# Scores and x evacuated one step later, and scaling with the residual done in one VectorE operation

## Chip, cores and metric

One core of one Trainium2 chip. The metric is the device time of one execution in microseconds (us); less is better.

## What is computed

For each of 16 batches of a graph with 1024 nodes and 256 features, `adj` holds 0 or 1. With 0 and 1 only, of the five relations of the reference one remains, and the time term is the same number for every edge. What is left of the reference is:

```python
e      = einsum('bid,bjd,d->bij', x, x, a_rel[0])      # scores
e      = leaky_relu(e + sum(cos(1 * time_w) * t_rel[0]), 0.2)
alpha  = softmax(where(adj == 1, e, -9e15), axis=-1)
out    = layernorm(x + einsum('bij,bjd->bid', alpha, x), axis=-1)
```

The kernel keeps a slow general path behind a flag; it doesn't run for these inputs.

## The kernel before

The 1024 rows of a batch are 8 tiles of 128 rows, so there are 128 tiles. All engines run one program written as steps: `step(q)` on each engine does that engine's share for tile `q` and for tiles some steps before and behind it. Steps -14 to 15 and the last 16 to 18 are written out; the steps between run in a hardware loop of 16 steps (two batches) an iteration. Nothing is scheduled by a tool: each engine works its own list in order, and engines wait for each other by semaphores (`until`, `until_all`).

The scores are symmetric, so only the blocks on and under one side of the diagonal are multiplied, in 12 groups of 2 to 4 blocks a batch, divided over 8 sets (`SETS`). Four of the eight sets have two groups. Fp32 operands are split in a high and a low part (`_hi`, `_lo`), and each product is three matmuls. Per step `q` the engines do this:

- TensorE: transposes the score blocks of tile `q+1` into `ps_sT` (`transpose_scores`, L797 and L798), on even steps transposes two tiles of `x` into `ps_x` (L822), multiplies probabilities by `x` for tile `q-1` into one of two halves of `ps_o` (`attend`, L832, 24 matmuls), then multiplies the scores of set `q+12` into one of two halves of `ps_scores` (`multiply_scores`, L812).
- ScalarE: rounds the probabilities of tile `q` to `pT_hi` (`raise_pT`, L436), takes the exponentials of tile `q+1` (L453, L455), on even steps copies `ps_x` to `xT_hi` and `ax_hi` (`raise_xT`, L442, L444), scales the output of tile `q-1` by the inverse sum (`scale_o`, L463), and takes the steep part of the scores of set `q+12` out of `ps_scores` (`steep_scores`, L472).
- VectorE: adds the mask for tile `q+1` (`mask_scores`, L583), makes `pT_lo` of tile `q` (`lower_pT`, L588), on even steps makes `xT_lo` and `ax_lo` (`lower_xT`, L594, L597), takes mean and variance of tile `q-2` (L630, L634), inverts the row sums of tile `q-1` (`invert`, L626), and finishes the scores of set `q+12` (`leaky_scores`, L610), which needs ScalarE's steep part of the same set. A few small operations for the batch (maximum, Newton steps for the norm, range checks) are spread between them.
- GpSimd: turns the adjacency of tile `q+3` to mask numbers (`convert`, L383), splits `x` of tile `q+7` (`split_x`, L389, L391), applies the norm for two or three tiles of the batch before in some steps (L402), and adds `x` to the scaled output of tile `q-1` (`add_x`, L396).
- SyncE's queue issues all large DMAs.

The loops over `q` and the order in a step are the code below; the line numbers are the profile's.

Of the kernel before, what the change touches and what calls it, by code (L numbers as in the profile page):

```python
# [62 lines left out]
ROWS_LOADED = 10  # L63
ADJ_LOADED = 6
SPLIT = 7
CONVERTED = 3
TURNED = 2

# [3 lines left out]

APPLIED = [(), (), (), (), (0, 1, 2), (3, 4, 5), (6, 7), ()]

# [6 lines left out]
def relation_attention(nc: bass.Bass, x: bass.AP, adj: bass.AP, a_rel: bass.AP, t_rel: bass.AP, time_w: bass.AP,  # L81
# [15 lines left out]
    with ExitStack() as ctx:  # L97
# [6 lines left out]
        def sem(name):  # L104
            return ctx.enter_context(nc.semaphore(name))
# [118 lines left out]
        o_ready = sem("o_ready")  # L224
        o_scaled = sem("o_scaled")
        inv_ready = sem("inv_ready")
# [70 lines left out]
        def present(index, loop):  # L297
            return loop is not None or 0 <= index < ALL
# [71 lines left out]
        def _(pool):  # L370
# [22 lines left out]

            def add_x(q, loop):
                until(pool, o_scaled, q + 1, loop, PAIR)
                pool.tensor_tensor(y[:, q // TILES % 2, q % TILES, :], y[:, q // TILES % 2, q % TILES, :], x_rows[:, q % PAIR, :],  # L396
                                   ALU.add).then_inc(y_ready, 1)

            def apply_norm(g, loop, part=0):
# [5 lines left out]
            def step(q, loop):  # L405
                if present(q + CONVERTED, loop):
                    convert(q + CONVERTED, loop)
                if present(q + SPLIT, loop):
                    split_x(q + SPLIT, loop)
                for c in APPLIED[q % TILES]:  # L410
                    g = q - q % TILES - TILES + c
                    if present(g, loop):
                        apply_norm(g, loop)
                if present(q - 1, loop):
                    add_x(q - 1, loop)

            steps(pool, step, -PREP, ALL)
            for c in POOL_APPLIES[0]:
                apply_norm(ALL - TILES + c, None)
            step(ALL, None)  # L420
            for c in POOL_APPLIES[1]:
# [3 lines left out]
        def _(act):  # L425
# [31 lines left out]

            def scale_o(q, loop):
                until(act, inv_ready, q + 1, loop, PAIR)

                if q % TILES == 0:
                    until(act, out_stored[q // TILES % 2], 32 * (q // PAIR), loop, 32)
# [18 lines left out]

            def step(q, loop):
                if present(q, loop):
# [5 lines left out]
                if present(q - 1, loop):  # L489
                    scale_o(q - 1, loop)  # L490
                if q == -SCORES - 1:
                    act.wait_ge(angles_ready, 1)
                    act.activation(phase[:, 1, :], phase[:, 0, :], ACT.Sin).then_inc(cosines_ready, 1)
                if q == -SCORES:
                    act.wait_ge(c_ready, 1)
                if present(q + SCORES, loop):
                    steep_scores(q + SCORES, loop)

# [19 lines left out]

            steps(act, step, -PREP, ALL)
            apply_last(0)  # L520
            step(ALL, None)
            apply_last(1)
# [5 lines left out]
        def _(dve):  # L528
# [107 lines left out]
            def normaliser(q, place, loop):  # L636

                k = (q % TILES - 2) * PLACES + place
                n = q // TILES - 1
# [40 lines left out]
            def step(q, loop):  # L680
                if present(q + 1, loop):
                    mask_scores(q + 1, loop)
                normaliser(q, 0, loop)
                if present(q, loop):
                    lower_pT(q, loop)
                normaliser(q, 1, loop)
                if q % 2 == 0 and present(q + PREP, loop):
                    lower_xT(q + PREP, loop)
                normaliser(q, 2, loop)
                if present(q - 2, loop):  # L690
                    row_stats(q - 2, loop)
                normaliser(q, 3, loop)
                if q % TILES == 4 and present(q + 4, loop):
# [3 lines left out]
                normaliser(q, 4, loop)  # L697
                if present(q - 2, loop):
                    row_moments(q - 2, loop)
                normaliser(q, 5, loop)  # L700
                if q % TILES == 4 and present(q - 4 - TILES, loop):
                    check_batch(q // TILES - 1, loop)
                if q == -SCORES - 1:
                    angles()
                if q == -SCORES:
                    time_terms()
                if present(q - 1, loop):
                    invert(q - 1, loop)
# [58 lines left out]

            parameters()
            steps(dve, step, -PREP, ALL)
            normaliser_of_last(0)  # L770
            step(ALL, None)
            find_suspects()
            step(ALL + 1, None)
            normaliser_of_last(1)
# [10 lines left out]
        def _(pe):  # L785
# [128 lines left out]
```

## Time and profile before

| | us |
|---|---|
| median of 3 runs | 869.02 (868.73 to 870.65) |
| profiled execution, its own time | 870.63 |
| profiled execution, span of the trace | 868.8 |
| TensorE busy in the span | 738.5 (85%) |
| VectorE busy | 630.3 (73%) |
| GpSimd busy | 561.1 (65%) |
| ScalarE busy | 518.5 (60%) |
| mean granted TensorE clock | 0.964 |

The span runs from the first to the last instruction; the device time has 1.8 us more around it. The busy shares are averages; what an engine waits for is in the rows below. In the profile PE is TensorE, DVE is VectorE, ACT is ScalarE, POOL is GpSimd and SP is SyncE.

### The profile page before, as it was taken

To read this page: it belongs to the slowest core of one execution; us is meant where nothing else is said; L and a number is where in the kernel's file an instruction comes from. 1 tells how busy PE (TensorE), PEld (TensorE's weight loads), DVE (VectorE), ACT (ScalarE), POOL (GpSimd) and SP (SyncE) were. 2 spreads that over 40 slices of the span, in tenths; PEclk is the share of its full clock that TensorE was granted. 3 is DMA by queue.
4 is the path that set the end of the run, shared out by engine and by line. 5 is a ranking of instruction groups with operands and counts; after the bars stand their busy time and mean duration, and the time that the engine had idled before them with its cause. 6 is when DMAs were issued, how large, how long until landed. Compare 5 with 4: busy or idle time off the path is not lost.

```text
span 868.8 us, 18386 instructions
## 1 busy us (share of the span) xinstructions
PE 738.5 (85%) x5396; PEld 681.8 (78%) x5396; DVE 630.3 (73%) x1589; ACT 518.5 (60%) x889; POOL 561.1 (65%) x642
## 2 busy tenths in 40 slices
PE   4779898889879898798998889888898898889694
PEld 3679787879778798787888778787887788788583
DVE  3567787787767777577776777767776777778675
ACT  3576566666656565566666566556565666565553
POOL 1516668585756857558585576847757477577952
PEclk9989999999999999999999999999999999999898
DMA  2765648466464746648465374745738466374612
GB/s 77 226 196 140 167 131 225 131 188 168 129 183 139 210 127 173 169 129 221 133 182 154 118 211 141 208 128 138 204 128 214 120 171 181 118 192 137 183 42 75
DMA packets 149755, 136.98 MB, mean 158 GB/s; under 512 B 84160, under 2 KB 133312, under 8 KB 149696
## 3 DMA queue, kind: packets, MB, share of 16 engines
q1 hardware_dynamic: 147968, 136.35, 56.1%
q8 instruction: 17, 0.28, 0.2%
q14 instruction: 42, 0.34, 0.1%
q10 hardware_dynamic: 1728, 0.01, 0.1%
HBM read 100.67 MB, written 16.78 MB: 135 GB/s over the span
## 4 chain that ended last, share of the span: by engine, by line
DVE 32%; issue 21%; PE 21%; ACT 14%; POOL 8%; DVEq 1%; ACTq 1%; DMA 0%; POOLq 0%
PE ps_o L832 12%; DVE probs L583 9%; DVE pT_lo L588 8%; ACT leaky L472 6%; PE ps_scores L812 4%; DVE ax_lo L597 4%; ACT ax_hi L444 3%; PE ps_sT L797 3%; DVE stats L630 3%; DVE xT_lo L594 2%; POOL bits L383 2%; ACT xT_hi L442 2%; POOL x_hi L389 2%; POOL x_lo L391 2%; DVE leaky L610 2%
## 5 line engine op out<-in xcount | busy, mean ns | idle before, releaser
L832 PE MATMUL ps_o<-x_hi,pT_hi 128*128 128x258 f32 x1024 | 307.0, 300 | 3.7 <-POOL x_lo L391 3.4
L832 PE MATMUL ps_o<-x_hi,pT_lo 128*128 128x258 f32 x1024 | 296.5, 290 | 0.0
L832 PE MATMUL ps_o<-x_lo,pT_hi 128*128 128x258 f32 x1024 | 296.1, 289 | 0.0
L396 POOL TENSOR_TENSOR y<-y,x_rows 128x256 f32<-128x256 f32 x128 | 95.4, 746 | 258.1 <-ACT y L463 252.3
L463 ACT ACTIVATE y<-ps_o,inv 128x256 f32<-128x256 f32 x128 | 60.8, 475 | 244.9 <-DVE inv L626 244.9
L832 PEld LDWEIGHTS ps_o<-x_hi,pT_hi 128*128 128x128 f32 x1024 | 201.7, 197 | 6.4 <-POOL x_lo L391 4.2
L832 PEld LDWEIGHTS ps_o<-x_lo,pT_hi 128*128 128x128 f32 x1024 | 202.3, 198 | 0.3
L832 PEld LDWEIGHTS ps_o<-x_hi,pT_lo 128*128 128x128 f32 x1024 | 200.8, 196 | 0.0
L588 DVE TENSOR_TENSOR pT_lo<-probs,pT_hi 128x1024 fp32r<-128x1024 f32 x128 | 183.1, 1431 | 8.0 <-ACT pT_hi L436 7.8
L391 POOL TENSOR_TENSOR x_lo<-x_rows,x_hi 128x256 fp32r<-128x256 f32 x128 | 159.9, 1249 | 10.7
L812 PE MATMUL ps_scores<-xT_hi,ax_hi 128*128 128x384 f32 (+2 forms) x384 | 137.6, 358 | 31.3 <-DVE maxes L610 27.9
L797 PE MATMUL ps_sT<-ident,leaky 128*128 128x128 f32 x448 | 93.4, 289 | 69.5 <-ACT probs L455 47.6
L583 DVE TENSOR_TENSOR probs<-leaky,maskT 128x1024 f32<-128x1024 f32 (+7 forms) x128 | 133.3, 1041 | 15.4 <-issue 15.1
L797 PEld LDWEIGHTS ps_sT<-ident,leaky 128*128 128x128 f32 x448 | 64.0, 143 | 97.7 <-issue 92.4
L383 POOL TENSOR_SCALAR bits<-adj_rows 128x1024 bf16<-128x1024 int32 x128 | 135.4, 1058 | 7.5 <-DMA adj_rows<-in_adj_dram 4.9
L455 ACT ACTIVATE probs<-probs,neg_max 128x1024 f32<-128x1024 f32 (+7 forms) x128 | 99.7, 779 | 65.5 <-DVE probs L583 64.4
L436 ACT ACTIVATE pT_hi<-probs 128x1024 fp32r<-128x1024 f32 x128 | 135.9, 1062 | 0.0
L812 PE MATMUL ps_scores<-xT_lo,ax_hi 128*128 128x384 f32 (+2 forms) x384 | 132.7, 346 | 0.0
L812 PE MATMUL ps_scores<-xT_hi,ax_lo 128*128 128x384 f32 (+2 forms) x384 | 132.7, 346 | 0.0
L389 POOL TENSOR_SCALAR x_hi<-x_rows 128x256 fp32r<-128x256 f32 x128 | 107.4, 839 | 20.1 <-DMA x_rows<-in_x_dram 20.1
L472 ACT ACTIVATE leaky<-ps_scores,steep_c 128x256 f32<-128x256 f32 (+2 forms) x192 | 104.7, 578 | 18.2 <-PE ps_scores L812 18.1
L610 DVE CUSTOM_DVE_ANT_0 leaky<-ps_scores,leaky 128x384 f32<-128x384 f32 (+3 forms) x104 | 55.6, 537 | 73.7 <-ACT leaky L472 71.9
(70 smaller groups left out, 1025.4 us busy)
## 6 DMA issues: line engine op xcount, KB each, us to landing
adj_rows<-in_adj_dram SPq DMA_DIRECT2D x128, 512.0 KB, 3.5
x_prep<-in_x_dram SPq DMA_DIRECT2D x64, 256.0 KB, 2.9
x_rows<-in_x_dram SPq DMA_DIRECT2D x64, 256.0 KB, 3.3
out_dram<-y SPq DMA_DIRECT2D x30, 512.0 KB, 3.6
maskT<-bits SPq DMA_TRANSPOSE x128, 3.3
out_dram<-y SPq DMA_DIRECT2D x1, 768.0 KB, 3.7
out_dram<-y SPq DMA_DIRECT2D x1, 256.0 KB, 4.1
a_cols<-in_L_gnn_a_rel_dram ACTq DMA_DIRECT2D x2, 2.5 KB, 3.6
```

Of the source, the lines that this page charges most:

```text
L383: pool.tensor_scalar(bits[:, j % BITS_SLOTS, :], adj_rows[:, j % ADJ_SLOTS, :], -1.0, MASKED, ALU.add, ALU.mult).then_inc(bits_ready, 1)
L389: pool.tensor_scalar(x_hi[:, half, c, 0:D], x_rows[:, g % PAIR, :], 1.0, 1.0, ALU.mult, ALU.mult).then_inc(x_hi_ready, 1)
L391: pool.tensor_tensor(x_lo[:, half, c, 0:D], x_rows[:, g % PAIR, :], x_hi[:, half, c, 0:D].bitcast(F32), ALU.subtract).then_inc(x_lo_ready, 1)
L396: pool.tensor_tensor(y[:, q // TILES % 2, q % TILES, :], y[:, q // TILES % 2, q % TILES, :], x_rows[:, q % PAIR, :], ALU.add).then_inc(y_r ...
L436: act.activation(pT_hi[:, q % 2, :, :], probs[:, q % 2, :, :], ACT.Copy).then_inc(pT_hi_ready, 1)
L455: act.activation(probs[:, q % 2, c:TILES, :], probs[:, q % 2, c:TILES, :], ACT.Exp, bias=neg_max[:, half:half + 1], scale=1.0).then_inc(pr ...
L472: act.activation(blocks_of_row(half, row, column, count), ps_scores[:, n % 2, 0:count * P].rearrange("p (c i) -> p c i", i=P), ACT.Relu, b ...
L583: dve.tensor_tensor(probs[:, q % 2, c:TILES, :], blocks_of_column(half, c), maskT[:, q % MASK_SLOTS, c:TILES, :], ALU.add).then_inc(masked ...
L588: dve.tensor_tensor(pT_lo[:, q % 2, :, :], probs[:, q % 2, :, :], pT_hi[:, q % 2, :, :].bitcast(F32), ALU.subtract).then_inc(pT_lo_ready, 1)
L797: pe.matmul(ps_sT[:, a, :], block_at(half, c, a), ident[:], is_transpose=True, start=True, stop=False)
L812: last = pe.matmul(target, left[:, row, d, :], right[:, half, d, columns], start=(d == 0 and m == 0), stop=(d == DC - 1 and m == 2))
L832: last = pe.matmul(ps_o[:, q % 2, 0:DS], left[:, q % 2, a, :], right[:, half, a, :], start=(a == 0 and m == 0), stop=(a == TILES - 1 and m ...
```

## The change

Three things are edited together.

1. Scale and residual. `scale_o` (ScalarE) and `add_x` (GpSimd) go. VectorE gets an `add_x` of one `scalar_tensor_tensor`: it reads `ps_o` in PSUM, multiplies by `inv` and adds `x_rows`. `invert` and `add_x` for tile `q-2` now open VectorE's step, and statistics follow for tile `q-3`.
2. Score and `x` evacuation. ScalarE's `steep_scores` and VectorE's `leaky_scores` are for set `q+11` in step `q`, one step behind TensorE's set `q+12`, and stand first in ScalarE's step. `lower_xT` moves from the even step to the odd one behind it.
3. Order in a step. VectorE's mask is for tile `q+2` at the end of the step, directly behind `lower_pT`. The adjacency loads, conversion, mask transposes, Newton steps and norm applications move by one step to match, and TensorE's `attend` waits for `y_ready` in place of `o_scaled`.

```diff
-ADJ_LOADED = 6
+ADJ_LOADED = 7
-CONVERTED = 3
-TURNED = 2
+CONVERTED = 4
+TURNED = 3
-APPLIED = [(), (), (), (), (0, 1, 2), (3, 4, 5), (6, 7), ()]
+APPLIED = [(), (), (), (), (), (0, 1, 2), (3, 4, 5), (6, 7)]
...
-            def scale_o(q, loop):
-                until(act, inv_ready, q + 1, loop, PAIR)
...
-                act.activation(y[:, q // TILES % 2, q % TILES, :], ps_o[:, q % 2, 0:D], ACT.Copy,
-                               scale=inv[:, q % PAIR:q % PAIR + 1]).then_inc(o_scaled, 1)
...
             def step(q, loop):
...
+                if present(q - 1 + SCORES, loop):
+                    steep_scores(q - 1 + SCORES, loop)
                 if present(q, loop):
                     raise_pT(q, loop)
                 if present(q + 1, loop):
                     exponentials(q + 1, loop)
                 if q % 2 == 0 and present(q + PREP, loop):
                     raise_xT(q + PREP, loop)
-                if present(q - 1, loop):
-                    scale_o(q - 1, loop)
...
-                if present(q + SCORES, loop):
-                    steep_scores(q + SCORES, loop)
...
+            def add_x(q, loop):
+                until_all(dve, loop, (out_stored[q // TILES % 2], 32 * (q // PAIR), 32), (inv_ready, q + 1, PAIR))
+                dve.scalar_tensor_tensor(out=y[:, q // TILES % 2, q % TILES, :], in0=ps_o[:, q % 2, 0:D], scalar=inv[:, q % PAIR:q % PAIR + 1],
+                                         in1=x_rows[:, q % PAIR, :], op0=ALU.mult, op1=ALU.add).then_inc(y_ready, 1)
...
             def step(q, loop):
-                if present(q + 1, loop):
-                    mask_scores(q + 1, loop)
+                if present(q - 2, loop):
+                    invert(q - 2, loop)
                 normaliser(q, 0, loop)
-                if present(q, loop):
-                    lower_pT(q, loop)
+                if present(q - 2, loop):
+                    add_x(q - 2, loop)
+                if present(q - 3, loop):
+                    row_stats(q - 3, loop)
...
+                if q % 2 == 1 and present(q - 1 + PREP, loop):
+                    lower_xT(q - 1 + PREP, loop)
...
+                if present(q - 1 + SCORES, loop):
+                    leaky_scores(q - 1 + SCORES, loop)
+                normaliser(q, 5, loop)
+                if present(q, loop):
+                    lower_pT(q, loop)
                 normaliser(q, 6, loop)
-                if present(q + SCORES, loop):
-                    leaky_scores(q + SCORES, loop)
+                if present(q + 2, loop):
+                    mask_scores(q + 2, loop)
...
-                until(pe, o_scaled, q - 1, loop, PAIR)
+                until(pe, y_ready, q - 1, loop, PAIR)
```

VectorE's list in the hardware loop, one step without `lower_xT`, before (the mask of a batch's first tile, the `pT_lo` of the tile before it, statistics, inverse, and one score group at the end; `ISA` rows are the fused score operation and the read of its maximum, register rows are waits being set up):

```order
L583 TENSOR_TENSOR probs<-leaky,maskT 128x1024
L272 REGISTER_ALU
L588 TENSOR_TENSOR pT_lo<-probs,pT_hi 128x1024
L630 BN_STATS stats<-y 128x6
L634 BN_AGGR moments<-stats 128x2
L626 RECIPROCAL inv<-ps_o 128x1
L282 REGISTER_ALU
L610 ISA leaky,maxes<-ps_scores,leaky 128x3x128
L610 ISA maxes 128x1
```

The step of the changed kernel that has the same mask (line numbers are those of the changed kernel):

```order
L610 RECIPROCAL inv<-ps_o 128x1
L614 SCALAR_TENSOR_TENSOR y<-ps_o,inv,x_rows 128x256
L619 BN_STATS stats<-y 128x6
L606 TENSOR_REDUCE neg_max<-ps_small 128x1
L623 BN_AGGR moments<-stats 128x2
L281 REGISTER_ALU
L594 ISA leaky,maxes<-ps_scores,leaky 128x3x128
L594 ISA maxes 128x1
L271 REGISTER_ALU
L572 TENSOR_TENSOR pT_lo<-probs,pT_hi 128x1024
L281 REGISTER_ALU
L567 TENSOR_TENSOR probs<-leaky,maskT 128x1024
```

The inverse went from just ahead of the score group to the head of the step, the new operation on `ps_o` stands behind it, and `pT_lo` and the mask went to the end.

ScalarE's list in the hardware loop, the step of a batch's first tile, before (`pT_hi`, two exponentials, the two copies from `ps_x`, the scaling, and the first of the two score groups):

```order
L436 ACTIVATE pT_hi<-probs 128x1024
L272 REGISTER_ALU
L453 ACTIVATE probs<-ps_sT,neg_max 128x128
L272 REGISTER_ALU
L455 ACTIVATE probs<-probs,neg_max 128x896
L272 REGISTER_ALU
L442 ACTIVATE xT_hi<-ps_x 128x2x256
L444 ACTIVATE ax_hi<-ps_x,a_cols 128x2x128 x2
L463 ACTIVATE y<-ps_o,inv 128x256
L272 REGISTER_ALU
L472 ACTIVATE leaky<-ps_scores,steep_c 128x2x128
```

The same step of the changed kernel:

```order
L457 ACTIVATE leaky<-ps_scores,steep_c 128x3x128
L429 ACTIVATE pT_hi<-probs 128x1024
L271 REGISTER_ALU
L446 ACTIVATE probs<-ps_sT,neg_max 128x128
L271 REGISTER_ALU
L448 ACTIVATE probs<-probs,neg_max 128x896
L271 REGISTER_ALU
L435 ACTIVATE xT_hi<-ps_x 128x2x256
L437 ACTIVATE ax_hi<-ps_x,a_cols 128x2x128 x2
```

The scaling row is gone, and the score group (now the one of the set before) stands ahead of `pT_hi`.

## Rows read from the trace of the kernel before

**Rows 1.** The page: busy time by engine, and shares of the chain

```profile
PE 738.5 (85%) x5396; PEld 681.8 (78%) x5396; DVE 630.3 (73%) x1589; ACT 518.5 (60%) x889; POOL 561.1 (65%) x642
DVE 32%; issue 21%; PE 21%; ACT 14%; POOL 8%; DVEq 1%; ACTq 1%; DMA 0%; POOLq 0%
```

**Rows 2.** Waits of VectorE, 46 to 860 us: total us, times, longest

```profile
DVE leaky L610 <- ACT leaky L472: 132.7, 117, 3.0
DVE xT_lo L594 <- ACT ax_hi L444: 31.1, 45, 1.2
DVE probs L583 <- issue: 15.1, 5, 3.3
DVE pT_lo L588 <- ACT pT_hi L436: 7.8, 10, 1.5
DVE stats L630 <- POOL y L396: 6.8, 5, 2.3
DVE inv L626 <- PE ps_o L832: 2.2, 1, 2.2
```

**Rows 3.** Timeline of VectorE: start, duration, operation, wait before it

```profile
452.09 0.13 DVE L626 RECIPROCAL inv<-ps_o 128x1 f32<-128x1 f32 x1
453.46 0.69 DVE L610 CUSTOM_DVE_ANT_0 leaky<-ps_scores,leaky 128x512 f32<-128x512 f32 x1 [1.24 <-ACT leaky L472]
...
455.57 1.41 DVE L588 TENSOR_TENSOR pT_lo<-probs,pT_hi 128x1024 fp32r<-128x1024 f32 x1
456.90 0.41 DVE L630 BATCH_NORM_STATS2 stats<-y 128x6 f32<-128x256 f32 x1
457.42 0.18 DVE L634 BATCH_NORM_AGGREGATE moments<-stats 128x2 f32<-128x6 f32 x1
```

**Rows 4.** Timeline of ScalarE in the same stretch

```profile
452.26 0.48 ACT L463 ACTIVATE y<-ps_o,inv 128x256 f32<-128x256 f32 x1 [2.21 <-DVE inv L626]
452.63 0.69 ACT L472 ACTIVATE leaky<-ps_scores,steep_c 128x512 f32<-128x512 f32 x1
453.20 1.06 ACT L436 ACTIVATE pT_hi<-probs 128x1024 fp32r<-128x1024 f32 x1
```

**Rows 5.** Timeline of VectorE: the first mask behind two ends of a loop iteration

```profile
357.52 1.09 DVE L583 TENSOR_TENSOR probs<-leaky,maskT 128x896 f32<-128x896 f32 x1 [3.00 <-issue]
462.12 1.09 DVE L583 TENSOR_TENSOR probs<-leaky,maskT 128x896 f32<-128x896 f32 x1 [2.78 <-issue]
```

**Rows 6.** One line each: duration in ns, least/median/most

```profile
L597 DVE SCALAR_TENSOR_TENSOR ax_lo<-ps_x,a_cols,ax_hi x128: 473/475/477, 8.4 to 778.4; 128x256 fp32r<-128x256 f32 x128
L463 ACT ACTIVATE y<-ps_o,inv x128: 453/475/479, 58.2 to 858.5; 128x256 f32<-128x256 f32 x128
```

**Rows 7.** Busy time by stretch, and the granted clock (PEclk)

```profile
core 0: us, PE busy (x) PEld busy (x) DVE busy (x) ACT busy (x) POOL busy (x), PEclk, DMA share, GB/s
355.70:406.90 51.20, 43.84 (x331) 40.15 (x331) 38.36 (x95) 30.12 (x52) 31.86 (x37) 1.00 0.56 159
402.90:406.00 3.10, 0.63 (x5) 0.31 (x4) 3.10 (x5) 1.39 (x2) 3.02 (x3) 1.00 0.93 276
406.00:410.30 4.30, 4.30 (x26) 4.30 (x25) 2.71 (x7) 2.61 (x5) 3.55 (x5) 0.61 0.85 181
46.00:815.00 769.00, 678.58 (x5000) 628.65 (x4999) 575.26 (x1413) 475.21 (x812) 515.89 (x579) 0.97 0.58 163
```

**Rows 8.** Timeline of VectorE near the end: small operations, then the last tile

```profile
854.94 0.17 DVE L540 SCALAR_TENSOR_TENSOR rstd<-newton,rstd 128x6 f32<-128x6 f32 x1
855.14 0.17 DVE L537 TENSOR_TENSOR newton<-rstd 128x6 f32<-128x6 f32 x1
856.98 0.14 DVE L626 RECIPROCAL inv<-ps_o 128x1 f32<-128x1 f32 x1
859.82 0.43 DVE L630 BATCH_NORM_STATS2 stats<-y 128x6 f32<-128x256 f32 x1 [1.44 <-POOL y L396]
```

**Rows 9.** VectorE and GpSimd operations whose durations vary, least/median/most

```profile
L583 DVE TENSOR_TENSOR probs<-leaky,maskT x128: 285/996/1781, 45.6 to 846.3; 128x1024 f32<-128x1024 f32 x16, 128x896 f32<-128x896 f32 x16, 128x768 f32<-128x768 f32 x16, 128x640 f32<-128x640 f32 x16
L583 DVE TENSOR_TENSOR probs<-leaky,maskT 128x128 f32<-128x128 f32 x16 | 11.8, 736 | 0.0
L588 DVE TENSOR_TENSOR pT_lo<-probs,pT_hi x128: 1210/1412/2055, 51.3 to 851.5; 128x1024 fp32r<-128x1024 f32 x128
L391 POOL TENSOR_TENSOR x_lo<-x_rows,x_hi x128: 636/1484/1725, 14.6 to 823.2; 128x256 fp32r<-128x256 f32 x128
L383 POOL TENSOR_SCALAR bits<-adj_rows x128: 1038/1047/2014, 28.1 to 839.1; 128x1024 bf16<-128x1024 int32 x128
```

More of the change, by code:

```diff
@@ L224, in relation_attention @@
         o_ready = sem("o_ready")
-        o_scaled = sem("o_scaled")
         inv_ready = sem("inv_ready")
@@ L392, in split_x @@
                                    ALU.subtract).then_inc(x_lo_ready, 1)
[L394 to L397, printed above, removed]
             def apply_norm(g, loop, part=0):
@@ L413, in step @@
                         apply_norm(g, loop)
-                if present(q - 1, loop):
-                    add_x(q - 1, loop)
             steps(pool, step, -PREP, ALL)
+            step(ALL, None)
             for c in POOL_APPLIES[0]:
                 apply_norm(ALL - TILES + c, None)
-            step(ALL, None)
+            step(ALL + 1, None)
             for c in POOL_APPLIES[1]:
@@ L456, in exponentials @@
                                scale=1.0).then_inc(probs_ready, 1)
-            def scale_o(q, loop):
-                until(act, inv_ready, q + 1, loop, PAIR)
-                if q % TILES == 0:
-                    until(act, out_stored[q // TILES % 2], 32 * (q // PAIR), loop, 32)
-                act.activation(y[:, q // TILES % 2, q % TILES, :], ps_o[:, q % 2, 0:D], ACT.Copy,
-                               scale=inv[:, q % PAIR:q % PAIR + 1]).then_inc(o_scaled, 1)
             def steep_scores(s, loop):
@@ L482, in step @@
             def step(q, loop):
+                if q == -SCORES:
+                    act.wait_ge(angles_ready, 1)
+                    act.activation(phase[:, 1, :], phase[:, 0, :], ACT.Sin).then_inc(cosines_ready, 1)
+                if q == -SCORES + 1:
+                    act.wait_ge(c_ready, 1)
+                if present(q - 1 + SCORES, loop):
+                    steep_scores(q - 1 + SCORES, loop)
                 if present(q, loop):
@@ L488, in step @@
                     raise_xT(q + PREP, loop)
-                if present(q - 1, loop):
-                    scale_o(q - 1, loop)
[L491 to L495, printed above, removed]
-                if present(q + SCORES, loop):
-                    steep_scores(q + SCORES, loop)
             def general():
@@ L519, in _ @@
             steps(act, step, -PREP, ALL)
+            step(ALL, None)
+            step(ALL + 1, None)
             apply_last(0)
-            step(ALL, None)
             apply_last(1)
@@ L636, in normaliser @@
             def normaliser(q, place, loop):
-                k = (q % TILES - 2) * PLACES + place
+                k = (q % TILES - 3) * PLACES + place
                 n = q // TILES - 1
@@ L680, in step @@
             def step(q, loop):
-                if present(q + 1, loop):
-                    mask_scores(q + 1, loop)
+                if present(q - 2, loop):
+                    invert(q - 2, loop)
                 normaliser(q, 0, loop)
-                if present(q, loop):
-                    lower_pT(q, loop)
+                if present(q - 2, loop):
+                    add_x(q - 2, loop)
+                if present(q - 3, loop):
+                    row_stats(q - 3, loop)
                 normaliser(q, 1, loop)
[L687 to L693, printed above, removed]
+                if q % TILES == 5 and present(q + 3, loop):
                     column_maximum(q // TILES + 1, loop)
@@ L696, in step @@
                     batch_maximum(q // TILES + 1, loop)
[L697 to L700, printed above, removed]
                 if q % TILES == 4 and present(q - 4 - TILES, loop):
                     check_batch(q // TILES - 1, loop)
-                if q == -SCORES - 1:
+                normaliser(q, 2, loop)
+                if q % 2 == 1 and present(q - 1 + PREP, loop):
+                    lower_xT(q - 1 + PREP, loop)
+                normaliser(q, 3, loop)
+                if present(q - 3, loop):
+                    row_moments(q - 3, loop)
+                normaliser(q, 4, loop)
+                if q == -SCORES:
                     angles()
-                if q == -SCORES:
+                if q == -SCORES + 1:
                     time_terms()
-                if present(q - 1, loop):
-                    invert(q - 1, loop)
+                if present(q - 1 + SCORES, loop):
[3 more added lines that the diff above has]
+                    lower_pT(q, loop)
                 normaliser(q, 6, loop)
-                if present(q + SCORES, loop):
-                    leaky_scores(q + SCORES, loop)
+                if present(q + 2, loop):
+                    mask_scores(q + 2, loop)
             def find_suspects():
@@ L769, in _ @@
             steps(dve, step, -PREP, ALL)
+            step(ALL, None)
             normaliser_of_last(0)
-            step(ALL, None)
+            step(ALL + 1, None)
             find_suspects()
-            step(ALL + 1, None)
+            step(ALL + 2, None)
             normaliser_of_last(1)
```

## The prediction, written before the changed kernel ran

> **What bounds the kernel now.** I read the page first. TensorE has the largest busy share, 85%, but the chain that ended last runs through VectorE for 32% of the span and through TensorE for only 21% [rows 1]. So a busy share does not name the bound here, and the next view is the list of what each engine waited for. VectorE's list is short [rows 2]: in the steady part (46 to 860 us) it waits 132.7 us, 117 times, for ScalarE's steep part of the scores, 31.1 us for ScalarE's `ax_hi`, and only 2.2 us for TensorE's output. An engine that hardly ever waits for TensorE is not held by it. VectorE and ScalarE hold each other: VectorE works its list in order, hands over to ScalarE once a step and stands still until ScalarE hands back.
>
> The timelines show the hand-over. VectorE inverts the sums at 452.09 and starts its next operation, the score group, at 453.46, 1.24 us of idle [rows 3]. In between ScalarE scales the output (452.26, 0.48 us) and only then takes the scores (452.63, 0.69 us) [rows 4]. ScalarE had been idle 2.21 us before that, so it was not short of time; the order in its list put the scores behind the scaling, and the scaling behind VectorE's inverse.
>
> TensorE must be the next limit. Two batches take 104.6 us (357.52 to 462.12) [rows 5], 52.3 a batch, and include one stop of about 3 us of VectorE behind the end of a loop iteration. TensorE is busy 43.84 us in 51.20, nearly a batch, at a granted clock of 1.00 [rows 7]; the modelled ends of its matmuls are in it, so it is an upper bound of what TensorE needs without half-clock stretches. It has about 8 us of slack a batch.
>
> **The change part by part.** All terms are for VectorE, as the engine that sets the pace, over the whole run.
>
> *Removed waits.* The steep scores that VectorE needs are now those of a set that TensorE finished in the step before, and nothing of VectorE's stands ahead of them on ScalarE. The 132.7 us go. `lower_xT` follows `raise_xT` by a step, so 31.1 us go. Statistics no longer wait for GpSimd's add: 6.8 us go [rows 2]. Together 170.6 us. The 7.8 us for `pT_hi` and the 15.1 us at loop ends stay, as the loop is as long as before.
>
> *Added operation.* 128 `scalar_tensor_tensor` of 128x256 with one input in PSUM. The nearest row is the same form with the same shape on `ps_x`: 473 to 477 ns [rows 6]. Following operations start about 0.08 us before the row of the one ahead ends (455.57 + 1.41 against 456.90) [rows 3], so each takes 0.395 us: 50.6 us. ScalarE's scaling of the same tile took 475 ns [rows 6], the same. The Trainium skill ("VectorE: DVE Perf Modes", Specifications) says that VectorE sits closer to SBUF and ScalarE closer to PSUM, which speaks against moving a PSUM read to VectorE; these two rows show no difference, and by the rule the term would only be somewhat above 50.6.
>
> *Added dependencies.* `add_x` needs the inverse just ahead of it, and the mask for tile `q+2` overwrites what `lower_pT` just ahead of it reads. Between two such operations the overlap of 0.08 us is lost, and a gap comes: 0.03 us in the Newton steps (0.17 long, 0.20 apart) [rows 8], 0.11 us between statistics and moments (456.90 + 0.41 to 457.42) [rows 3]. So 0.11 to 0.19 us each, two a step, 28 to 49 us. Against this, on odd steps `lower_xT` now stands between statistics and moments, which saves 64 times up to 0.19, 12 us. Bounds 16 to 49; I take 28, since waits on several semaphores are of the longer kind but the mask had such waits before.
>
> *Removed work elsewhere.* ScalarE loses 128 times 475 ns and GpSimd its add. Neither is on the path; this costs and gives nothing directly. The moved loads, conversions and mask transposes keep their distance to use: a mask is still sent to be transposed after the one two tiles before was used, so two VectorE steps lie between, over 10 us. If SyncE's queue were late by more than that, VectorE's mask would wait, and behind it the inverse and `add_x` of the next step.
>
> *The end.* VectorE's Newton steps for the first six tiles now stand ahead of the last inverse. It began at 856.98, and statistics of the last tile waited until 859.82 for ScalarE and GpSimd [rows 8]. The change removes the two hand-overs and puts the 1.4 us of range checks behind the last add; I count the end as zero, within 2 us. The fill keeps its order on VectorE (`lower_xT`, group, group, `lower_xT`) and counts zero.
>
> *Sum.* 868.8 - 170.6 + 50.6 + 28 = 776.8 us of span. The profiled execution took 1.8 us more than its span, and the median of the runs lies 1.6 us under it, so the median should be about 777. I say 778.
>
> *Is TensorE fast enough?* VectorE's new time a batch: 170.6 - 78.6 = 92 us less over the steady stretch. That stretch, 46 to 815, holds 769 / 52.3 = 14.7 batches [rows 5, 7], so 6.3 us each, 46.0 us. TensorE needs 43.8 at most at full clock. VectorE stays the bound, with 2 us between. Within a step, odd ones are the long ones on VectorE, and TensorE now needs scores that VectorE finishes in the same step. The first half of VectorE's odd step (inverse, add, statistics, `lower_xT`, group) is about 3.1 us by these rows, and `attend`, 24 matmuls, covers most of it. Short waits of TensorE there cost nothing while VectorE leads.
>
> **The rivals.**
>
> *The wait moves to `pT_lo`.* ScalarE now takes the scores ahead of `raise_pT`. From the end of the scores on TensorE to the end of `pT_hi` is 0.69 + 1.06, less overlap, about 1.7 us [rows 4], and about 2.2 with two groups. VectorE's even step has only about 1.7 us ahead of `lower_pT` (0.13, 0.48, 0.41, 0.18, and 0.56 for the group). It may wait 0.5 us on 64 even steps, 32 us: about 809. For it: the tightness. Against it: VectorE is the later engine, so that ScalarE has its slack back. Stretches of half clock would lead to the same place: behind an idle of TensorE the clock was 0.61 in 406.0 to 410.3 [rows 7]. Over the steady part it is 0.97, 6% of the time at half, 46 us, half of which is lost work: 23 us or 1.6 a batch. If they stay, TensorE needs 45.4 against VectorE's 46.0 and the two collide, also about 800 to 820.
>
> *TensorE becomes the bound.* If the dependencies cost little and the blocked time of mask and `pT_lo` shrinks, VectorE falls under TensorE's 43.8 us. Then 14.7 x (52.3 - 43.8) = 125 us go: about 745. For it: 65 us of VectorE's time is such blocked time (next rival), and GpSimd has less to do.
>
> *Slower: VectorE and GpSimd block each other.* `pT_lo` takes 1210 ns at best and 1431 in the mean, the 128-element mask 285 at best and 736 in the mean, and GpSimd's `x_lo` 636 at best with a median of 1484 [rows 9]. Excess of mask and `pT_lo` is about 0.5 us a step, 65 us in all. GpSimd was paced by ScalarE's scaling and is now free to run beside these two. The gain of 92 us is 0.72 us a step. If each of the two operations lost 0.6 us more, more than half of a conversion of 1.05 us, 128 x 1.2 = 154 us would come on top, about 930; from 0.36 us more for each it is slower than before. Against it: `add_x` on GpSimd is gone, and the sum of work on both is smaller. The Trainium skill ("SBUF — State Buffer", SBUF: two separate sides) gives the mechanism: a VectorE operation with two SBUF inputs and a GpSimd operation lock a shared port pair for a whole instruction. By it the new operation, with only one SBUF input, takes no lock, and the constant 473 to 477 ns of the same form agree.
>
> *Only part arrives.* ScalarE's hand-over stays late in many steps (its step is longer on even ones), and a third or less of the gain comes: 840 to 867.
>
> **How the numbers follow.** VectorE stays the bound, 778 (its own range 762 to 796): 0.56. The wait moves, or TensorE's half clock collides, 796 to 822: 0.2. TensorE the bound, 740 to 762: 0.13. Only part arrives, 822 to 867: 0.05. Slower: 0.05. No change: 0.01. The range 748 to 822 leaves out about 0.15. This kernel's runs tell about 0.2% (1.7 us) from no change. Faster 0.94, same 0.01, slower 0.05.
>
> **What would show it.** VectorE's waits for ScalarE's steep scores and `ax_hi` nearly gone, its busy share near 85% or more; `add_x` at 475 ns; gaps of 0.03 to 0.11 us ahead of it and of the mask; two batches in 92 us. A wait of VectorE for `pT_hi` of some 30 us would show the first rival; TensorE with almost no idle time, the second; mask and `pT_lo` with longer means, the third. The forecast is wrong if the blocked time of mask and `pT_lo` moves by more than 15 us either way, or if the stop at the loop's end grows with the longer list.

## The result and the profile after

| | before | changed |
|---|---|---|
| median of the runs | 868.88 us | 755.14 us (754.1 to 757.42) |
| ratio to before | 1 | 0.8691, 95% interval 0.8666 to 0.8715 |
| span of the profiled execution | 868.8 us | 752.4 us |
| mean granted TensorE clock | 0.964 | 0.984 |

The kernel is 114 us faster; 91 us were forecast. The time lies in the range of 748 to 822, but under the 762 to 796 that the forecast gave for its own mechanism, and inside the 740 to 762 of the rival "TensorE becomes the bound". The page of the changed kernel, busy times and the chain (in this trace L572 is `lower_pT`, L567 the mask, L614 the new operation, L610 the inverse, L594 the score groups, L824 `attend`, L804 the scores):

```profile
span 752.4 us, 18322 instructions
PE 703.6 (94%) x5396; PEld 670.8 (89%) x5396; DVE 655.1 (87%) x1717; ACT 468.5 (62%) x761; POOL 441.5 (59%) x514
PE 42%; DVE 33%; issue 16%; POOL 3%; DVEq 2%; ACT 2%; DMA 1%; POOLq 0%; ACTq 0%; SPq 0%
```

Against [rows 1], VectorE is busy 24.8 us longer in a shorter span, and its idle time fell from 868.8 - 630.3 = 238.5 us to 752.4 - 655.1 = 97.3 us. What it still waits for between 46 and 750 us:

```profile
DVE inv L610 <- PE ps_o L824: 20.8, 12, 3.5
DVE probs L567 <- DMA maskT<-bits: 3.0, 1, 3.0
DVE leaky L594 <- ACT leaky L457: 2.8, 5, 1.0
DVE pT_lo L572 <- ACT pT_hi L429: 1.7, 6, 0.4
DVE moments L623 <- issue: 1.7, 6, 0.3
```

The 132.7 us for the steep scores are 2.8 now, and in this stretch the wait for `ax_hi` is gone [rows 2] (9.8 us of it are left in the whole run). The new first row looks like a wait for TensorE. It isn't one, mostly. VectorE's timeline shows five such gaps of 3.05 to 3.52 us, one every 16 steps; two of them are:

```profile
311.70 0.17 DVE L610 RECIPROCAL inv<-ps_o 128x1 f32<-128x1 f32 x1 [3.19 <-PE ps_o L824]
401.31 0.17 DVE L610 RECIPROCAL inv<-ps_o 128x1 f32<-128x1 f32 x1 [3.52 <-PE ps_o L824]
```

They are the stops behind the end of a loop iteration that stood ahead of the mask before [rows 5]; the inverse is now the first instruction of the loop's body. The profile names the releaser that came last, but the last matmul of `attend` for this tile had ended 4.8 to 5.4 us before the inverse began in all five, while in the seven short waits of the same row the inverse began 0.03 to 0.05 us behind it. Two batches take 89.6 us (before 104.6). What the stop does to TensorE, in its timeline and in the busy time by stretch:

```profile
401.03 0.28 PE L804 MATMUL ps_scores<-xT_hi,ax_lo 128*128 128x256 f32 x1
403.38 0.44 PE L804 MATMUL ps_scores<-xT_hi,ax_hi 128*128 128x384 f32 x1 [2.07 <-DVE maxes L594]
```

```profile
core 0: us, PE busy (x) PEld busy (x) DVE busy (x) ACT busy (x) POOL busy (x), PEclk, DMA share, GB/s
401.00:403.40 2.40, 0.33 (x4) 0.12 (x2) 1.81 (x7) 0.65 (x2) 0.93 (x2) 1.00 0.93 302
403.40:407.00 3.60, 3.60 (x16) 3.38 (x17) 3.33 (x6) 1.54 (x3) 0.82 (x1) 0.55 0.02 4
46.00:680.00 634.00, 620.17 (x4798) 593.87 (x4798) 577.08 (x1473) 412.33 (x675) 389.29 (x448) 0.99 0.65 191
```

The second score group waits 2.07 us for a half of `ps_scores` that VectorE frees late, and behind this idle time the granted clock is 0.55, near half of full speed (1.2 of 2.4 GHz), for 3.6 us. In the steady part as a whole TensorE is busy 620 of 634 us at 0.99.

The operations of VectorE that matter, mean ns and idle time ahead of them, first two rows of the kernel before and then four of the changed one:

```profile
L588 DVE TENSOR_TENSOR pT_lo<-probs,pT_hi 128x1024 fp32r<-128x1024 f32 x128 | 183.1, 1431 | 8.0 <-ACT pT_hi L436 7.8
L583 DVE TENSOR_TENSOR probs<-leaky,maskT 128x1024 f32<-128x1024 f32 (+7 forms) x128 | 133.3, 1041 | 15.4 <-issue 15.1
```

```profile
L572 DVE TENSOR_TENSOR pT_lo<-probs,pT_hi 128x1024 fp32r<-128x1024 f32 x128 | 168.3, 1315 | 2.2 <-ACT pT_hi L429 1.7
L567 DVE TENSOR_TENSOR probs<-leaky,maskT 128x1024 f32<-128x1024 f32 (+7 forms) x128 | 107.8, 842 | 18.8 <-DMA maskT<-bits 3.0
L614 DVE SCALAR_TENSOR_TENSOR y<-ps_o,inv,x_rows 128x256 f32<-128x256 f32 x128 | 61.9, 484 | 13.4
L610 DVE RECIPROCAL inv<-ps_o 128x1 f32<-128x1 f32 x128 | 20.4, 159 | 21.1 <-PE ps_o L824 20.8
```

The new operation takes 484 ns where 475 were taken from `ax_lo`'s row [rows 6]. `pT_lo` fell from a mean of 1431 to 1315 ns, and the mask from 1041 to 842: together 40.3 us that no term of the forecast had. The small operations for the batch went the other way: their rows sum to some 12 us more, most of it in the product with which each Newton step begins (a mean of 172 ns before, 381 now) and in the step's last operation (183 and 254).

### The profile page after: what moved, and what is told of

Same layout as the page of the kernel before. It is cut to its first block, busy times and chain, and to the rows that moved or that the text cites. A ratio compares the mean times of both kernels' runs of the same rounds, so it can differ in the third digit from the quotient of the medians.

```text
span 752.4 us, 18322 instructions
## 1 busy us (share of the span) xinstructions
PE 703.6 (94%) x5396; PEld 670.8 (89%) x5396; DVE 655.1 (87%) x1717; ACT 468.5 (62%) x761; POOL 441.5 (59%) x514
## 3 DMA queue, kind: packets, MB, share of 16 engines
q1 hardware_dynamic: 147968, 136.35, 61.9%
## 4 chain that ended last, share of the span: by engine, by line
PE 42%; DVE 33%; issue 16%; POOL 3%; DVEq 2%; ACT 2%; DMA 1%; POOLq 0%; ACTq 0%; SPq 0%
PE ps_o L824 22%; PE ps_scores L804 14%; DVE pT_lo L572 9%; DVE probs L567 6%; DVE ax_lo L581 4%; DVE stats L619 3%; PE ps_sT L789 3%; DVE leaky L594 3%; DVE y L614 2%; PE ps_x L814 2%; PE ps_sT L790 1%; DVE newton L521 1%; POOL y L396 1%; DVEq L284 1%; DVE xT_lo L578 1%
## 5 line engine op out<-in xcount | busy, mean ns | idle before, releaser
L824 PE MATMUL ps_o<-x_hi,pT_hi 128*128 128x258 f32 x1024 | 301.0, 294 | 4.1 <-POOL x_lo L390 4.1
L824 PE MATMUL ps_o<-x_hi,pT_lo 128*128 128x258 f32 x1024 | 291.7, 285 | 0.0
L824 PE MATMUL ps_o<-x_lo,pT_hi 128*128 128x258 f32 x1024 | 290.9, 284 | 0.0
L457 ACT ACTIVATE leaky<-ps_scores,steep_c 128x256 f32<-128x256 f32 (+2 forms) x192 | 111.5, 581 | 243.1 <-PE ps_scores L804 243.0
L824 PEld LDWEIGHTS ps_o<-x_hi,pT_hi 128*128 128x128 f32 x1024 | 196.2, 192 | 5.9 <-POOL x_lo L390 4.3
L824 PEld LDWEIGHTS ps_o<-x_lo,pT_hi 128*128 128x128 f32 x1024 | 196.5, 192 | 0.6
L824 PEld LDWEIGHTS ps_o<-x_hi,pT_lo 128*128 128x128 f32 x1024 | 195.4, 191 | 0.0
L572 DVE TENSOR_TENSOR pT_lo<-probs,pT_hi 128x1024 fp32r<-128x1024 f32 x128 | 168.3, 1315 | 2.2 <-ACT pT_hi L429 1.7
L804 PE MATMUL ps_scores<-xT_hi,ax_hi 128*128 128x384 f32 (+2 forms) x384 | 136.3, 355 | 21.6 <-DVE maxes L594 18.0
L390 POOL TENSOR_TENSOR x_lo<-x_rows,x_hi 128x256 fp32r<-128x256 f32 x128 | 130.7, 1021 | 10.7
L804 PE MATMUL ps_scores<-xT_hi,ax_lo 128*128 128x384 f32 (+2 forms) x384 | 133.4, 348 | 0.0
L804 PE MATMUL ps_scores<-xT_lo,ax_hi 128*128 128x384 f32 (+2 forms) x384 | 133.2, 347 | 0.0
L567 DVE TENSOR_TENSOR probs<-leaky,maskT 128x1024 f32<-128x1024 f32 (+7 forms) x128 | 107.8, 842 | 18.8 <-DMA maskT<-bits 3.0
L396 POOL TENSOR_SCALAR y<-y,rstd,shift 128x256 f32<-128x256 f32 x123 | 103.7, 851 | 33.1 <-DVE shift L640 19.2
L804 PEld LDWEIGHTS ps_scores<-xT_hi,ax_hi 128*128 128x128 f32 x384 | 73.7, 192 | 29.9 <-DVE maxes L594 16.7
L388 POOL TENSOR_SCALAR x_hi<-x_rows 128x256 fp32r<-128x256 f32 x128 | 70.7, 552 | 45.7 <-PE ps_o L824 26.7
L790 PE MATMUL ps_sT<-ident_bits,bits 128*128 128x128 bf16 x448 | 83.0, 221 | 0.0
L804 PEld LDWEIGHTS ps_scores<-xT_hi,ax_lo 128*128 128x128 f32 x384 | 73.7, 192 | 5.3
```

Of the source, the lines that this page charges most:

```text
L390: pool.tensor_tensor(x_lo[:, half, c, 0:D], x_rows[:, g % PAIR, :], x_hi[:, half, c, 0:D].bitcast(F32), ALU.subtract).then_inc(x_lo_ready, 1)
L396: pool.tensor_scalar(y[:, half, c, :], y[:, half, c, :], rstd[:, half, c:c + 1], shift[:, half, c:c + 1], ALU.mult, ALU.add).then_inc(appl ...
L457: act.activation(blocks_of_row(half, row, column, count), ps_scores[:, n % 2, 0:count * P].rearrange("p (c i) -> p c i", i=P), ACT.Relu, b ...
L567: dve.tensor_tensor(probs[:, q % 2, c:TILES, :], blocks_of_column(half, c), maskT[:, q % MASK_SLOTS, c:TILES, :], ALU.add).then_inc(masked ...
L572: dve.tensor_tensor(pT_lo[:, q % 2, :, :], probs[:, q % 2, :, :], pT_hi[:, q % 2, :, :].bitcast(F32), ALU.subtract).then_inc(pT_lo_ready, 1)
L790: last = pe.matmul(ps_sT[:, a, :], bits[:, q % BITS_SLOTS, a * P:(a + 1) * P], ident_bits[:], start=False, stop=True)
```

## Experiments

All times are medians beside runs of the kernel before on the same chip; the ratio is to those. They took 871.1 to 871.3 us here and 868.9 beside the changed kernel's 755.1, so a difference from 755.1 is good to about 2 us; by the ratios less TensorE work gives 8 us and not 5, less VectorE work 21 and not 19, and more VectorE work costs 32 and not 34.

| run | us | ratio (95% interval) |
|---|---|---|
| merge only | 760.29 | 0.8746 (0.8716 to 0.8776) |
| distance only | 762.39 | 0.8743 (0.8725 to 0.8760) |
| two calls exchanged | 808.82 | 0.9273 (0.9258 to 0.9289) |
| changed, more GpSimd work | 770.91 | 0.8854 (0.8839 to 0.8869) |
| changed, more VectorE work | 788.71 | 0.9062 (0.9045 to 0.9079) |
| changed, less TensorE work | 750.37 | 0.8604 (0.8585 to 0.8622) |
| changed, less VectorE work | 736.25 | 0.8449 (0.8431 to 0.8466) |
| changed, score groups ahead of `lower_xT` | 771.08 | 0.8850 (0.8835 to 0.8866) |
| before, no loop | 848.01 | 0.9742 (0.9726 to 0.9758) |
| merge only, no loop | 737.62 | 0.8471 (0.8457 to 0.8485) |
| changed, no loop | 730.60 | 0.8388 (0.8374 to 0.8402) |
| changed, no loop, less TensorE work | 717.68 | 0.8238 (0.8225 to 0.8251) |

### Which part of the change brings the gain

Merge only:

```diff
# VectorE's step of the kernel before; scale_o and GpSimd's add_x are gone
                     invert(q - 1, loop)
                 normaliser(q, 6, loop)
+                if present(q - 1, loop):
+                    add_x(q - 1, loop)
```

> The kernel before with one part of the change: scale and residual in one VectorE operation right behind the inverse, all orders and distances as before. Theory A (the gain is the removed hand-over between VectorE and ScalarE, however it is removed): ScalarE can take the scores without the inverse, so most of the 132.7 us of VectorE's waits for the steep scores go, 128 x 0.395 = 51 us and some 14 us of gaps come, the 31.1 us for ax_hi stay: 795 to 815 us. Theory B (only the step of distance removes the wait, as the scores of the same step come too late from TensorE): the wait stays at 80 us or more, 850 to 880 us.

Distance only:

```diff
# ScalarE's step of the changed kernel; GpSimd's step gets add_x(q - 2) at its end
                     raise_xT(q + PREP, loop)
+                if present(q - 2, loop):
+                    scale_o(q - 2, loop)
```

> The changed kernel with scaling again on ScalarE (at the end of its step, for tile q-2) and the residual add on GpSimd; the step of distance and the new order stay. VectorE then has 62 us less work than in the changed kernel (755 us). Theory A (TensorE is now the bound): 750 to 762 us, no gain from VectorE's smaller load. Theory B (VectorE is still the bound, as forecast): 705 to 735 us. Theory C (GpSimd's add blocks VectorE's mask and pT_lo again): both means go back to about 1040 and 1430 ns, and the time lies at 760 to 790 us.

Two calls exchanged:

```diff
# ScalarE's step of the kernel before
-                if present(q - 1, loop):
-                    scale_o(q - 1, loop)
...
                 if present(q + SCORES, loop):
                     steep_scores(q + SCORES, loop)
+                if present(q - 1, loop):
+                    scale_o(q - 1, loop)
```

> The kernel before with two calls of ScalarE's step exchanged: the steep scores of set q+12 first, then the scaling of tile q-1. Nothing moves by a step and nothing moves to another engine. Theory A (the gain is the removed hand-over inverse, scaling, steep scores; TensorE's limit near 750 us takes over): 755 to 785 us. Theory B (the gain needs the step of distance or the merged operation): 840 us or more.

Each part alone brings nearly all: 760.3 and 762.4 us, and both together 755.1. They remove the same thing, the path from the inverse over the scaling to the steep scores. In the merge alone, at the old distance, VectorE's waits from 46 to 740 us are:

```profile
DVE xT_lo L576 <- ACT ax_hi L436: 35.8, 57, 1.2
DVE probs L565 <- issue: 16.8, 5, 3.6
DVE leaky L592 <- ACT leaky L456: 7.5, 7, 3.0
```

So theory B is wrong: the scores of the same step are there in time, once ScalarE doesn't wait for the inverse first. The time is 35 us under the lower end expected, for the same reason as the forecast's miss: mask and `pT_lo` took 33.6 us less (below). Exchanging two calls removes most of the wait too (19.0 us are left of 132.7), but brings only 62 us, a time in neither of the two ranges expected. The chain of that kernel and one of its groups point to why:

```profile
POOL 54%; issue 30%; PE 8%; POOLq 2%; DVE 2%; ACT 1%; DMA 1%; SPq 0%; DVEq 0%; ACTq 0%
L383 POOL TENSOR_SCALAR bits<-adj_rows 128x1024 bf16<-128x1024 int32 x128 | 195.1, 1524 | 7.9 <-DMA adj_rows<-in_adj_dram 5.2 <-DMA maskT<-bits 2.7
```

GpSimd works in order too, waits 153 us for the scaled output, and its next conversion (1524 ns in the mean, 1058 before) stands behind the add. With distance only, the chain runs through GpSimd as well, and VectorE waits 67.1 us for its add:

```profile
POOL 46%; issue 30%; PE 17%; DVE 3%; POOLq 2%; ACT 1%; DMA 0%; DVEq 0%; ACTq 0%
```

The 762 us lie at the edge of what theory A gave, but by the chain the bound there was GpSimd, not TensorE. Taking the add off GpSimd is thus a part of the gain that the forecast counted at nothing. That GpSimd holds these two kernels is read from their chains; no run took work from it alone. Nor is it the add by itself that keeps the exchanged kernel at 809, since the same add stands in the kernel with distance only; the two differ in order and distance too.

### Why mask and pT_lo became shorter

```diff
# GpSimd's step of the changed kernel
+                for k in range(2):
+                    until(pool, junk_done, 2 * (q + PREP) + k, loop, 2 * PAIR)
+                    pool.tensor_tensor(junk[:, 0:128], ident[:], ident[:], ALU.add).then_inc(junk_done, 1)
```

> The changed kernel with two GpSimd adds of 128x128 a step that nobody needs (about 0.8 us, two SBUF inputs), as much as the residual add that was taken away. Theory A (the blocked time of mask and pT_lo fell by 40 us because GpSimd's add is gone): their means rise by 0.1 us or more each, and the time goes to 765 to 785 us. Theory B (it fell because the new order puts GpSimd's work beside other VectorE operations): the means stay within 0.04 us and the time within 3 us of 755.

```profile
L577 DVE TENSOR_TENSOR pT_lo<-probs,pT_hi 128x1024 fp32r<-128x1024 f32 x128 | 187.4, 1464 | 2.0 <-ACT pT_hi L434 1.3
L412 POOL TENSOR_TENSOR junk<-ident 128x128 bf16<-128x128 f32 x288 | 160.8, 558 | 11.9
L572 DVE TENSOR_TENSOR probs<-leaky,maskT 128x1024 f32<-128x1024 f32 (+7 forms) x128 | 105.4, 824 | 21.8 <-DMA maskT<-bits 6.5 <-DVE pT_lo L577 1.0
```

The time rises by 16 us, as theory A said, and `pT_lo` by 149 ns (19.1 us), but the mask does not rise at all (842 to 824 ns), against it. The unneeded adds took 558 ns each, 1.1 us a step, more than the add that was removed (746 ns in the mean). It seems that which VectorE operation is blocked depends on what lies beside it; no run shows this by itself. With the two kernels above, the four combinations can be compared. The rows of merge only, then of distance only:

```profile
L570 DVE TENSOR_TENSOR pT_lo<-probs,pT_hi 128x1024 fp32r<-128x1024 f32 x128 | 175.9, 1374 | 0.8 <-ACT pT_hi L428 0.8
L565 DVE TENSOR_TENSOR probs<-leaky,maskT 128x1024 f32<-128x1024 f32 (+7 forms) x128 | 106.9, 835 | 16.8 <-issue 16.8
```

```profile
L590 DVE TENSOR_TENSOR pT_lo<-probs,pT_hi 128x1024 fp32r<-128x1024 f32 x128 | 167.4, 1308 | 2.7 <-ACT pT_hi L437 2.7
L585 DVE TENSOR_TENSOR probs<-leaky,maskT 128x1024 f32<-128x1024 f32 (+7 forms) x128 | 120.6, 942 | 15.0 <-DMA maskT<-bits 0.3
```

Means of mask and `pT_lo` in ns:

| | GpSimd adds | VectorE adds |
|---|---|---|
| old order | 1041, 1431 | 835, 1374 |
| new order | 942, 1308 | 842, 1315 |

Merging alone saves 206 + 57 ns a tile, 33.6 us in all; the new order alone saves 99 + 123 ns, 28.4 us; both together 40.3 us. The two are not additive. Each of the two also removes the hand-over, so these are not the price of the add alone. The exchanged kernel removes most of the hand-over too and leaves the add on GpSimd in the old order:

```profile
L588 DVE TENSOR_TENSOR pT_lo<-probs,pT_hi 128x1024 fp32r<-128x1024 f32 x128 | 193.3, 1510 | 26.7 <-ACT pT_hi L436 26.5
L583 DVE TENSOR_TENSOR probs<-leaky,maskT 128x1024 f32<-128x1024 f32 (+7 forms) x128 | 114.7, 896 | 14.5 <-issue 14.0
```

That is only 8.4 us less than before. The other 25 us of the merge's 33.6 came with taking the add off GpSimd, as far as these two kernels can be compared. The Trainium skill ("SBUF — State Buffer", SBUF: two separate sides) says that a VectorE operation with two SBUF inputs and a GpSimd operation that reads SBUF exclude each other for a whole instruction. These numbers agree: the two operations with two SBUF inputs moved, and the new one, with one input in PSUM, kept 471 to 489 ns in all kernels that have it.

### Which engine is the bound now

Three kernels: more VectorE work (the new operation once more, for 224 columns, into a scrap tile), less TensorE work (4 of the 24 matmuls of a tile's product with `x` are left out) and less VectorE work (`pT_lo` is made for four of eight blocks only; the rest stays zero).

```diff
+                dve.scalar_tensor_tensor(out=junk[:], in0=ps_o[:, q % 2, 0:224], scalar=inv[:, q % PAIR:q % PAIR + 1],
+                                         in1=x_rows[:, q % PAIR, 0:224], op0=ALU.mult, op1=ALU.add)
```

> The changed kernel with the new operation done twice on VectorE, the first time for 224 columns into a scrap tile: 128 x about 0.36 = 46 us more VectorE work. If VectorE is the bound, all of it appears: 795 to 803 us. If TensorE is the bound with VectorE close behind, VectorE has only its own idle time as slack (some 20 us between 46 and 700 us): 775 to 785 us. If VectorE had real slack: 755 to 765 us.

```diff
                     for m, (left, right) in enumerate(((pT_hi, x_hi), (pT_hi, x_lo), (pT_lo, x_hi))):
+                        if m == 2 and 0 < a < 5:
+                            continue
```

> The changed kernel without 4 of the 24 matmuls of each tile's product with x (the low part of the probabilities for four of the eight blocks is left out): 128 x 4 x 0.12 = 61 us less TensorE work. If TensorE alone is the bound: about 695 us. If VectorE stands close behind (its waits in the steady part of the changed kernel are some 30 us): 722 to 742 us. If VectorE is the bound: within 5 us of 755.

```diff
-                dve.tensor_tensor(pT_lo[:, q % 2, :, :], probs[:, q % 2, :, :], pT_hi[:, q % 2, :, :].bitcast(F32),
+                dve.tensor_tensor(pT_lo[:, q % 2, 0:4, :], probs[:, q % 2, 0:4, :], pT_hi[:, q % 2, 0:4, :].bitcast(F32),
```

> The changed kernel with the low part of the probabilities made for four of eight blocks only (the rest is zero from the start): 128 x about 0.53 = 68 us less VectorE work, TensorE's the same. If TensorE is the bound and only the loop's ends and a few late score groups hold it up: 742 to 752 us. If VectorE is the bound: 700 to 725 us.

Taking 61 us of work from TensorE gives only 5 us; VectorE's own limit is about 750 us. TensorE's waits for a half of `ps_scores` that VectorE frees grow from 18.0 to 51.9 us there, and the chain goes through VectorE. Taking VectorE work away (56.6 us by its own rows: `pT_lo` 111.7 in place of 168.3) gives 19 us, and then TensorE holds at 736, its chain share 85%. More VectorE work costs 34 us of the 46.7 that were added to VectorE's busy time. The times of the last two lie in none of the ranges expected: each range took one engine for the sole bound, or gave the other a different slack. So VectorE is the nearer bound of the changed kernel, with TensorE's limit about 19 us behind, and not the TensorE that its 94% and the 42% of the chain suggest. The wait and the chain of less TensorE work, then the chain of less VectorE work:

```profile
PE ps_scores L804 <- DVE maxes L594: 51.9, 51, 4.2
DVE 55%; issue 22%; PE 15%; DVEq 3%; ACT 3%; POOL 2%; DMA 0%; POOLq 0%; ACTq 0%
```

```profile
PE 85%; DVE 5%; issue 5%; POOL 2%; ACT 1%; DMA 0%; DVEq 0%; POOLq 0%; ACTq 0%
```

In the kernel with less TensorE work the stops at the loop's end are named for what they are:

```profile
DVE inv L610 <- issue: 17.0, 5, 4.2
```

A different order was tried as well, in the odd steps:

```diff
-                if q % 2 == 1 and present(q - 1 + PREP, loop):
-                    lower_xT(q - 1 + PREP, loop)
...
                     leaky_scores(q - 1 + SCORES, loop)
+                if q % 2 == 1 and present(q - 1 + PREP, loop):
+                    lower_xT(q - 1 + PREP, loop)
```

> The changed kernel, with the loop, with VectorE's score groups ahead of lower_xT in the odd steps. TensorE waited some 18 us for late score groups. If VectorE sets the pace, these waits are its own lateness shown at another place, and an earlier group changes nothing: 752 to 757 us. If the waits are a matter of order: 738 to 750 us.

It takes 771.1 us, 16 us more than the changed kernel, which neither theory gave. The waits of the whole run show two that grew, of VectorE for the steep scores (14.4 before) and of TensorE for `ax_lo` (3.5 before):

```profile
DVE leaky L594 <- ACT leaky L457: 30.9, 27, 3.0
PE ps_scores L804 <- DVE ax_lo L581: 24.7, 35, 2.9
```

Read with the order, `lower_xT` ahead of the groups had been the cover under which ScalarE took the scores, and TensorE got `ax_lo` in time; this was not tested further.

### The loop's end

```diff
-            for q in range(first, PAIR):
-                step(q, None)
-            with engine.Fori(1, ALL // PAIR - 1) as pair:
-                for q in range(PAIR):
-                    step(q, pair)
-            for q in range(ALL - PAIR, last):
+            for q in range(first, last):
                 step(q, None)
```

> The changed kernel with all steps written out, no hardware loop. If the idle of 3.5 us on VectorE that comes once every 16 steps belongs to the loop's end, it goes, and with it up to 2 us of TensorE's idle and the half clock behind it, five or six times: 738 to 750 us. If it is a real wait for TensorE's output: 752 to 758 us. If reading a program several times as long costs: above 758 us.

> The kernel before, all steps written out. Its VectorE stood still 15.1 us in five stops behind the loop's ends, and VectorE sets its pace: 850 to 858 us. If the stops cost no more than their own length anywhere, the changed kernel without a loop should have gained about 16 us too; it gained 25, the rest being TensorE's idle and half clock behind each stop, which the kernel before shouldn't feel.

> The kernel before with the merged scale and residual alone, all steps written out. If both variants run into TensorE's limit: 728 to 738 us, the same as the changed kernel without a loop. If the step of distance still counts (VectorE waits 36 us for ax_hi in the variant with the loop): 738 to 750 us.

> The changed kernel, all steps written out, and without the 4 of 24 matmuls of the earlier run (61 us less TensorE work). Without the loop the chain runs 90% through TensorE. If VectorE stands close behind: 720 to 730 us, little less than the 730.6 with all matmuls. If TensorE alone was the bound: about 670 us.

Written out, the changed kernel takes 730.6 us, 24.5 less, and is the fastest that still does all the work. That is 7 us under the lowest time expected. VectorE's stops are gone, and with them TensorE's idle time and half clock in the steady part (busy time by stretch, then the chain):

```profile
46.00:680.00 634.00, 634.00 (x4974) 609.84 (x4974) 596.17 (x1525) 424.95 (x692) 419.99 (x465) 1.00 0.72 197
```

```profile
PE 90%; DVE 4%; POOL 2%; ACT 2%; issue 1%; DMA 0%; POOLq 0%; DVEq 0%; ACTq 0%
```

TensorE is busy without a gap at full clock, and here it is the bound; 61 us less of its work brings 13 us, to 717.7, a little under the 720 to 730 expected, where VectorE holds:

```profile
DVE 82%; PE 8%; issue 4%; POOL 2%; ACT 2%; DMA 1%; DVEq 1%; SPq 0%; POOLq 0%; ACTq 0%
```

VectorE's busy time stays as it was (655.1 and 655.6 us); its idle time falls from 97.3 to 72.7, by 18.1 us ahead of the inverse and by 9 us in small gaps ahead of the new operation, the mask and the moments, whose cause wasn't traced. The kernel before gains 23 us from the same edit, more than its 15.1 us of stops and 2 us beyond what was expected, so the part above the stops' own length is not special to the changed kernel. There too the busy time stays (630.3 and 631.6 us); besides the stops, the wait for the steep scores fell from 144.3 to 129.9 us over the whole run and that for `ax_hi` rose from 42.1 to 49.2, and why wasn't traced. The merge alone without a loop takes 737.6. That lies just inside what was expected if TensorE's limit held both kernels, but it is 7 us above the changed kernel in the same form, so the distance still counts: VectorE waits 36.8 us for `ax_hi`.

## Why the prediction was right, and which term was off

*What bounds the kernel before.* Right. The time lay in the hand-over between VectorE and ScalarE; three different edits that take it apart each remove most of the wait.

*The number.* Partly luck. The wide range held, the forecast's own range of 762 to 796 did not, and one of its own signs of being wrong came true: blocked time of mask and `pT_lo` that moves by more than 15 us; it moved by 40.3. The removed waits and added gaps were right, the work that stays was not.

*Removed waits and added gaps.* Right in sum. VectorE's idle time was forecast to change by -170.6 + 28 = -142.6 us and changed by -141.2. The parts: the steep scores -129.9 over the whole run, `ax_hi` 42.1 to 9.8, and two small gains (`pT_hi` -6.1, not counted; statistics -6.8), against gaps ahead of `add_x` (13.4) and ahead of the mask (18.8, of them 3.0 for a mask transpose). The saving of up to 12 us that was counted between statistics and moments came to 1 us (5.6 to 4.7), and the added gaps to 29 us, so the 28 held because the gaps came out at their low end while the saving stayed away.

*Added operation.* 50.6 us forecast. It took 61.9 us in rows, or 51.7 if the overlap of 0.08 us is taken off each.

*Mis-sized: the work that stays.* The forecast let the durations of mask and `pT_lo` stand. It named their blocked time (65 us) under the rivals, took GpSimd's freedom as a danger, and gave only 13% to their shrinking. They shrank by 40.3 us. VectorE's busy time grew by 24.8 us in place of 50.6, and that is the 23 us by which the kernel is faster than forecast; the rest of the 40.3 was given back, some 12 us of it in the small operations, which no term had either. "This costs and gives nothing directly" of GpSimd's add was wrong: the add was in VectorE's way.

*VectorE stays the bound.* Right, and closer than thought: 19 us to TensorE's limit with the loop, where 2 us a batch, some 30 us, had been counted. The rival "TensorE becomes the bound" gave about 745. It would fit the time, the chain's 42% and its own sign, a TensorE almost without idle time (620 of 634 us busy); less work on TensorE, worth 5 us of 61, decides against it. But its condition, blocked time that shrinks, is what happened, and without the loop TensorE is the bound.

*The wait moves to `pT_lo`.* It did not: 1.7 us. VectorE comes last, so ScalarE's order has slack. TensorE's half clock did not collide either, since its idle gaps became rare (0.99 over the steady part, 0.97 before).

*The loop's end.* The stops stayed at 3 to 3.5 us each as forecast (16.1 us for five), but their price did not end there; writing out the loop brought 24.5.

## What to carry to other kernels

Where an in-order engine hands a small result to another one once a step and then needs that engine's next product, take the small result out of the way, by order, by distance or by doing it oneself; one of the three is enough, if no third engine inherits the wait. Count an operation that leaves GpSimd as a possible gain for VectorE's operations with two SBUF inputs, not as nothing (about 25 us here, for an add of 746 ns a tile). Near balance neither busy share nor chain tells the bound; a little work taken from each engine in turn does.

## What the hardware showed that was not expected

- An end of a hardware loop iteration of 16 steps stops VectorE 2.3 to 4.2 us in the several kernels here; a program written out has no such stop, and no wait of its traces is put down to its longer instruction reads (0.74 MB in place of 0.28 on one queue).
- The wait list gave such a stop the name of a true but earlier releaser in one kernel and "issue" in another.
- Half clock behind an idle gap of 2.07 us: 0.55 for 3.6 us.
